# The last expert layer over expert-sorted tiles of each token's two experts, with the product of Silu and gate on GpSimd

**Profile.** How to read it: one execution, slowest core, us unless ns; L and a number is a source line. 1 busy time by engine, 2 the same in 40 slices (tenths; PEclk the granted TensorE clock), 3 DMA queues, 4 the chain that set the end, 5 groups by cost and what they waited for, 6 DMA issues and landing times.

```text
span 567.2 us, 9221 instructions
## 1 busy us (share of the span) xinstructions
PE 531.6 (94%) x3538; PEld 471.2 (83%) x3538; DVE 332.5 (59%) x825; ACT 221.9 (39%) x487; POOL 159.3 (28%) x122
## 2 busy tenths in 40 slices
PE   4999999999999999969889978999899999999996
PEld 2799999966999999748777657899776888888896
DVE  5946763565467634864556883045658555555553
ACT  1750003445500024556644578702665222233212
POOL 2507775400077707223521475100110000000000
PEclk9999999999999999989977989999999999999999
DMA  9100003000000033020000000000000000000002
GB/s 309 44 16 1 1 17 124 1 1 0 1 2 1 1 111 95 20 74 1 1 1 1 1 0 2 2 1 1 0 1 1 1 1 0 2 1 2 0 2 75
DMA packets 9051, 12.99 MB, mean 23 GB/s; under 512 B 2688, under 2 KB 6912, under 8 KB 8752
## 3 DMA queue, kind: packets, MB, share of 16 engines
q1 hardware_dynamic: 7248, 11.48, 6.0%
q10 hardware_dynamic: 1696, 0.72, 0.5%
q0 software_dynamic: 64, 0.20, 0.1%
HBM read 11.35 MB, written 1.05 MB: 22 GB/s over the span
## 4 chain that ended last, share of the span: by engine, by line
PE 85%; DVE 6%; ACT 5%; issue 1%; DMA 1%; ACTq 0%; DVEq 0%
PE bank L612 19%; PE bank L982 10%; PE bank L704 7%; PE bank L706 7%; PE bank L705 7%; PE bank L575 4%; PE bank L581 3%; PE bank L675 3%; PE bank L922 3%; PE bank L956 3%; PE bank L649 3%; PE bank L559 2%; PE bank L625 2%; DVE X_tm L1653 2%; PE bank L600 2%; ACT xn_tm L1126 1%
## 5 line engine op out<-in xcount | busy, mean ns | idle before, releaser
L439 POOL TENSOR_TENSOR ring<-band,pw 128x640 f32<-128x640 f32 x54 | 85.0, 1600 | 108.9 <-PE bank L612 91.8
L612 PE MATMUL bank<-ring,G 128*128 128x128 f32 x960 | 107.5, 275 | 0.0
L612 PEld LDWEIGHTS bank<-ring,G 128*128 128x128 f32 x960 | 107.4, 192 | 0.0
L1300 ACT ACTIVATE sil<-bank,b 128x512 f32<-128x512 f32 x64 | 43.6, 688 | 84.7 <-PE bank L706 84.7
L1770 DVE SCALAR_TENSOR_TENSOR act<-bank,b,sil 128x512 f32<-128x512 f32 x64 | 47.6, 750 | 34.1 <-ACT sil L1300 34.0
L439 DVE TENSOR_TENSOR ring<-band,pw 128x640 f32<-128x640 f32 x42 | 58.5, 1427 | 12.5 <-PE bank L612 12.5
L982 PEld LDWEIGHTS bank<-W,act 128*128 128x128 f32 x512 | 60.8, 192 | 2.6 <-issue 0.5
L982 PE MATMUL bank<-W,act 128*128 128x128 f32 x512 | 61.0, 275 | 0.0
L704 PE MATMUL bank<-xl,W1h 128*128 128x512 f32 x128 | 53.1, 415 | 0.0
L1780 DVE SCALAR_TENSOR_TENSOR X_tm<-bank,routing,X_tm 128x128 f32<-128x128 f32 x128 | 36.0, 344 | 28.1 <-PE bank L982 28.1
L705 PE MATMUL bank<-xh,W1l 128*128 128x512 f32 x128 | 50.6, 395 | 0.0
(11 more groups left out here) (225 smaller groups left out, 967.8 us busy)
## 6 DMA issues: line engine op xcount, KB each, us to landing
W1r<-in_W SPq DMA_DIRECT2D x8, 256.0 KB, 2.8
band<-in_band SPq DMA_DIRECT2D x4, 480.0 KB, 7.9
band<-in_band SPq DMA_DIRECT2D x1, 1920.0 KB, 7.5
W<-in_W SPq DMA_DIRECT2D x1, 1024.0 KB, 4.9
out<-fin SPq DMA_DIRECT2D x4, 256.0 KB, 2.2
x_in<-in_x SPq DMA_DIRECT2D x2, 256.0 KB, 3.6
x_in<-in_x ACTq DMA_DIRECT2D x2, 256.0 KB, 4.0
betw<-in_betw SPq DMA_DIRECT2D x1, 512.0 KB, 3.6
```

The costliest lines, as they stand in the source:

```text
L439: return eng.tensor_tensor(ring[:, (layer * NG + g) % RING].rearrange("p k (c w) -> p k c w", c=GC), band[:, g].unsqueeze(2).to_broadcast( ...
L612: ins = pe.matmul(p[:, i * P:(i + 1) * P], G[:, g, kh * B:kh * B + P], ring[:, (layer * NG + g) % RING, kh], start=(kh == 0), stop=(kh == ...
L1300: empties(act.activation(sil[:, n % 2, f], ps(key)[:], ACT.Silu, bias=b1[:, e, f:f + 1]), key)
```

**Starting point.**

- time, median of 2 runs: 569.05 us (568.8 to 569.3)
- the profiled execution's own time: 569.11 us
- its span: 567.2 us
- mean granted clock of TensorE: 0.982
- PE busy: 531.6 us (94%), 3538 instructions
- DVE busy: 332.5 us (59%), 825
- ACT busy: 221.9 us (39%), 487
- POOL busy: 159.3 us (28%), 122

**Reference program.**

```python
t = t + _L3_attn_ref(_ln_t(t), ...)
t = t + _L3_ffn_ref(_ln_t(t), ...)

def _L3_ffn_ref(x, Wg, bg, W1, b1, W2, b2):
    D, DFF, E, K = (128, 256, 8, 2)
    logits = jnp.einsum('bsd,de->bse', x, Wg) + bg
    topk_vals, topk_idx = jax.lax.top_k(logits, K)
    topk_w = jax.nn.softmax(topk_vals, axis=-1)
    one_hot = jax.nn.one_hot(topk_idx, n_experts, dtype=x.dtype)
    weights_per_expert = jnp.einsum('bske,bsk->bse', one_hot, topk_w)
    h = jnp.einsum('bsd,edf->bsef', x, W1) + b1
    a, g = jnp.split(h, 2, axis=-1)
    act = jax.nn.silu(a) * g
    expert_out = jnp.einsum('bsef,efd->bsed', act, W2) + b2
    return jnp.einsum('bse,bsed->bsd', weights_per_expert, expert_out)
```

**Modification.** The last expert layer computes only what the routing has chosen. The tokens are taken in two halves of 1024. For each half VectorE picks both experts of each token, TensorE counts with a triangular matrix and a matrix of ones which slot each choice gets when the choices are sorted by expert, each expert's slots begin at a multiple of 128, and GpSimd scatters the normalised rows (with token number, first expert and two weights behind them, `ROW` = 132 floats) by indirect DMA into those slots of a buffer in HBM, which SyncE loads back. 1024 tokens with two choices fill at most 23 tiles of 128 slots, so there are 46 tiles; empty slots hold a row number beyond the bounds and are not written. Each tile is turned, split, multiplied by the whole `W1` of its expert (chosen by an index read into a register on TensorE and VectorE), given its bias on VectorE, passed through Silu on ScalarE, multiplied by the gate on GpSimd, turned, multiplied by `W2`, weighted on ScalarE and scattered by GpSimd to `y_hbm`, from where SyncE loads the rows of both choices and VectorE adds them to `X_tm`. The attention of the second half is worked after the logits of the first, and the sends of the second half lie in the tile loop. The bias of the second projection is added as before.

```diff
-LAG = 8
-ACTS = LAG + 2
+ROW = P + 4
+NTH = NT // 2
+TILES = 2 * NTH + E8 - 1
+SLOTS = TILES * P
+BATCHES = -(-TILES // TPS)
+TURN_LAG, DOWN_LAG = 3, 5
+RING_X = 4
+SEND_FROM = 11
+EXP_AT = 4
+RANK_AT, BIAS_AT, FINISH_AT = 6, 12, 13
...
+def first_tile(batch):
+    return TILES * (batch // BATCHES) + TPS * (batch % BATCHES)
+def tiles_of(batch):
+    return min(TPS, TILES - TPS * (batch % BATCHES))
+def gathered_at(m):
+    return [q for q in range(2 * BATCHES) if max(0, first_tile(q) - 2) == m]
...
+            def load_rows(g):
+                sp.wait_ge(rows_sent[g], 16 * 2 * NTH)
+                for q in range(BATCHES):
+                    first, n = TPS * q, tiles_of(q)
+                    sp.dma_start(rows[g][:, first:first + n],
+                                 rows_hbm[g][P * first:P * (first + n)].rearrange("(j p) c -> p j c", p=P)).then_inc(rows_in[q], 16)
+            def load_y(g):
+                if g:
+                    sp.wait_ge(y_added, 2)
+                last = TILES * (g + 1) - 1
+                for i in range(4):
+                    sp.wait_ge(y_sent[(last - i) % 4], 16 * y_slot_uses(last - i))
+                for s in (2 * g, 2 * g + 1):
+                    for k in range(2):
+                        first = k * T + s * SEG
+                        i = TPS * (s % 2)
+                        sp.dma_start(y_in[:, k, i:i + TPS],
+                                     y_hbm[first:first + SEG].rearrange("(t p) c -> p t c", p=P)).then_inc(y_in_sem[s], 16)
+            def store(s):
+                wait(sp, emptied(("F", s)))
                 sp.dma_start(out[2 * s:2 * s + 2].rearrange("b c h w -> c b (h w)"),
                              fin[:, 2 * s:2 * s + 2].rearrange("p b h w -> p b (h w)")).then_inc(dma["out"], 16)
+            load_rows(0)
+            load_rows(1)
+            load_y(0)
+            store(0)
+            store(1)
+            load_y(1)
+            store(2)
+            store(3)
...
+            def send_row(g, k, t):
+                pool.indirect_dma_start(rows_hbm[g], bass.IndirectOffsetOnAxis(ap=slot[:, g, k, t:t + 1], axis=0),
+                                        xn_tm[:, NTH * g + t], None, bounds_check=SLOTS - 1,
+                                        oob_is_err=False).then_inc(rows_sent[g], 16)
+            def rows_ready(g):
+                for s in (2 * g, 2 * g + 1):
+                    wait(pool, normed(3, s))
+                pool.wait_ge(rows_weighted, g + 1)
+                pool.wait_ge(slotted, g + 1)
+            def send_y(m):
+                g, n = m // TILES, m % TILES
+                if n == 0:
+                    pool.wait_ge(rows_indexed, g + 1)
+                wait(pool, emptied(("yy", m)))
+                pool.indirect_dma_start(y_hbm, bass.IndirectOffsetOnAxis(ap=y_row[:, g, n:n + 1], axis=0),
+                                        ys[:, m % 4], None, bounds_check=2 * T - 1,
+                                        oob_is_err=False).then_inc(y_sent[m % 4], 16)
+            pool.wait_ge(tokens_numbered, 1)
+            pool.wait_ge(dma["pad"], 32)
+            rows_ready(0)
+            for k in range(2):
+                for t in range(NTH):
+                    send_row(0, k, t)
             wait(pool, filled(("qf", NJ - 1, NS - 1)))
             lay_biases(1, b2e)
-            low_half(3)
+            def gated_act(m):
+                pool.wait_ge(silu_done, m + 1)
+                if m >= 3:
+                    wait(pool, filled(("at", m - 3)))
+                pool.tensor_tensor(act_[:, m % 3], hb[:, m % 3, DFF:2 * DFF], sil[:, m % 3], ALU.mult).then_inc(act_done, 1)
+            for m in range(2 * TILES + DOWN_LAG + 1):
+                if m < 2 * TILES:
+                    gated_act(m)
+                if m > DOWN_LAG:
+                    send_y(m - DOWN_LAG - 1)
+                if m == SEND_FROM:
+                    rows_ready(1)
+                if SEND_FROM <= m < SEND_FROM + NTH:
+                    for k in range(2):
+                        send_row(1, k, m - SEND_FROM)
...
+            turn_out3(0)
+            turn_normed(2, 2)
+            attend(3)
+            turn_normed(2, 3)
+            project3(0)
+            values3(2)
+            turn_out3(1)
+            values3(3)
+            key_features(8)
+            project3(1)
+            key_features(9)
+            key_features(10)
             turn_normed(3, 0)
+            key_features(11)
+            key_features(12)
+            logits(1, 0)
+            key_features(13)
+            turn_normed(3, 1)
+            key_features(14)
+            key_features(15)
+            logits(1, 1)
+            query_features(2)
+            query_features(3)
+            rank(0)
+            for b in range(4, B):
+                contexts(b)
+                if b >= 5:
+                    attend(b - 1)
+            turn_out3(2)
             attend(B - 1)
             project3(2)
-            logits(1, 0)
             turn_out3(3)
-            turn_normed(3, 1)
+            project3(3)
+            for s in (2, 3):
+                turn_normed(3, s)
+                logits(1, s)
...
+            def gather(q):
+                g = q // BATCHES
+                key = ("xg", q)
                 p = bank_for(key)
+                pe.wait_ge(rows_in[q % BATCHES], 16 * (g + 1))
+                for i in range(tiles_of(q)):
+                    ins = pe.transpose(p[:, i * P:(i + 1) * P], rows[g][:, TPS * (q % BATCHES) + i, 0:P], ident[:])
+                fills(ins, key)
+            def up(m):
+                g, n = m // TILES, m % TILES
+                q = BATCHES * g + n // TPS
+                if n == 0:
+                    pe.wait_ge(placed, g + 1)
+                expert[m] = pe.value_load(tile_index[0:1, g, n:n + 1], min_val=0, max_val=E8 - 1)
+                if n % TPS == 0:
+                    wait(pe, emptied(("xg", q)))
+                key = ("h", m)
+                p = bank_for(key)
+                x = slice(n % TPS * P, (n % TPS + 1) * P)
+                wh = W1h[:, bass.ds(expert[m], 1)].rearrange("p a f -> p (a f)")
+                wl = W1l[:, bass.ds(expert[m], 1)].rearrange("p a f -> p (a f)")
+                fills(split_matmul(p[:], gh[:, q % RING_X, x], gl[:, q % RING_X, x], wh, wl), key)
...
+            def turn_act(m):
+                key = ("at", m)
+                p = bank_for(key)
+                pe.wait_ge(act_done, m + 1)
                 for f in range(2):
-                    wait(pe, emptied(("g", e, s, f)))
-                for i in range(TPS):
-                    for f in range(2):
-                        ins = pe.matmul(p[:, i * P:(i + 1) * P], act_[:, n % ACTS, f, i * P:(i + 1) * P], W2[:, e, f],
-                                        start=(f == 0), stop=(f == 1))
+                    ins = pe.transpose(p[:, f * P:(f + 1) * P], act_[:, m % 3, f * P:(f + 1) * P], ident[:])
...
+                    ins = pe.matmul(p[:, 0:P], actT[:, m % 3, f], W2[:, bass.ds(expert[m], 1), f].rearrange("p a c -> p (a c)"),
+                                    start=(f == 0), stop=(f == 1))
...
+                    gather(q)
+                if m < 2 * TILES:
+                    up(m)
+                if TURN_LAG <= m < 2 * TILES + TURN_LAG:
+                    turn_act(m - TURN_LAG)
+                if m >= DOWN_LAG:
+                    down(m - DOWN_LAG)
+                if m == RANK_AT:
+                    rank(1)
+                if m == BIAS_AT:
+                    turn_weights(1)
+                    expert_biases(1)
+                if m == TILES + FINISH_AT:
+                    turn_back(0)
+                    turn_back(1)
+            turn_back(2)
+            turn_back(3)
...
+            def gathered_high(q):
+                key = ("xg", q)
+                wait(act, filled(key))
+                n = tiles_of(q) * P
+                copy(gh[:, q % RING_X, 0:n], ps(key)[:, 0:n]).then_inc(high_taken, 1)
+            def silu(m):
+                wait(act, emptied(("h", m)))
+                if m >= 3:
+                    act.wait_ge(act_done, m - 2)
+                act.activation(sil[:, m % 3], hb[:, m % 3, 0:DFF], ACT.Silu).then_inc(silu_done, 1)
+            def turned_act(m):
+                key = ("at", m)
+                wait(act, filled(key))
+                if m >= 3:
+                    wait(act, filled(("yy", m - 3)))
+                empties(copy(actT[:, m % 3], ps(key)[:, 0:2 * P].rearrange("p (f t) -> p f t", f=2)), key)
+            def scaled_y(m):
+                g, n = m // TILES, m % TILES
+                key = ("yy", m)
+                if n == 0:
+                    act.wait_ge(rows_indexed, g + 1)
+                wait(act, filled(key))
+                if m >= 4:
+                    act.wait_ge(y_sent[m % 4], 16 * y_slot_uses(m - 4))
+                empties(act.activation(ys[:, m % 4], ps(key)[:, 0:P], ACT.Copy, scale=y_weight[:, g, n:n + 1]), key)
+            def finished(s):
```

(205 more changed lines are left out.)

419 lines of the change are left out of this document (233 added, 186 removed).

**Outcome.** The kernel now needs 1.5% more time.

The changed kernel takes 577.65 us (575.56 to 579.74, two runs), against 569.05 us before: a ratio of 1.0146, with a 95% interval of 1.0074 to 1.0218. It is slower by about 1.5%: no change at all lies outside the interval, a loss of 2% inside it.

A forecast was written before the change was run, and what follows sets the result against it. The prediction gave GpSimd the most work in the tile loop, with TensorE no longer bounding: loop start 430 us, plus 101 us of loop, plus 15 us of end, make 546 us, range 522 to 582.

The forecast's parts named there:

- TensorE's share falls from 147 to 58 us and it no longer bounds: Last expert layer: 46 tiles at about 1.26 us of TensorE replace 32 steps of 4.59 us, so TensorE stops bounding.
- GpSimd needs 1.8 us a tile, 101 us in all: Tile loop: product and 1.1 us scatter for 46 tiles make 83 us, 16 second-half sends add 18 us.
- The loop starts at 430 us: Before the tile loop: first-half routing, sends, reload and all second-half attention delay its start from near 402 to 430 us.
- 13 to 15 us behind the last product: Kernel's end: scatters' landing, reload of y, two sums, turn back and store take 13 to 15 us, against 6.7 before.
- Idle stretches could lower TensorE's clock: Tile loop: a lowered clock could make a tile cost TensorE up to 2.5 us, so that it bounds again.
- At 1.7 us a scatter the kernel ends at 583 us: Tile loop, strongest case against the forecast: 62 dear scatters add 37 us; slower had chance 0.21 overall.

**Why the prediction was wrong.**

The prediction was that the kernel ends at 546 us and is faster by 4%; it took 577.65 us and is slower by 1.5%. The time lies inside the range of 522 to 582 us.

**Main cause.** The change takes the last expert layer off TensorE, which needed 147 us for it, and puts it on GpSimd, one queue that carries 46 products (0.75 us each), 46 scatters (1.01 us) and 16 row sends (0.98 us), with 13.1 us of gaps ahead of the DMAs: 109.9 us, in a loop of 132.8 us from the first product to the last scatter. That saves only 22.8 us of the stage's length, where the forecast had the loop at 101 us, and the loop begins 26.4 us later and the end behind it is 7.1 us longer, both nearly as forecast: 33.5 us lost against 22.8 us saved. With the product alone put back on VectorE, where it takes 0.418 us, the kernel took 563.76 us, 1% faster than before; with the scatters replaced by plain stores of SyncE it took 555.57 us; with the second half's routing left out 565.32 us, and with its sends left out too 542.33 us. All four are below the 568 to 569 us of the kernel before; the last three are single executions, and the 565.32 us is below it by no more than that kernel's own runs differ.

**"TensorE's share falls from 147 to 58 us and it no longer bounds": right in kind, low in size.** A matmul of 128 columns in f32 shows as two entries of 0.111 us, so `W2` takes four entries a tile, not two, and by these entries a tile costs TensorE an estimated 1.48 us, 68 us in all. With the product on VectorE twelve products followed each other at 1.63 us on average, with TensorE busy for 17.38 of 18 us. It did not matter here, since GpSimd takes 1.94 us.

**"GpSimd needs 1.8 us a tile, 101 us in all": the term that missed.** The guesses were close one by one: the scatter 1.01 us for 1.1, the product 0.75 for 0.65, and 1.94 us a tile with the gap of 0.17 us. Queued work comes to 109.9 us, 9 us more than forecast; the forecast had no term for the 13.1 us of gaps. The step that failed is that this sum was taken for the length of the loop. GpSimd also waits, for 22.9 us of it:

- 11.4 us in the first twelve tiles, where VectorE, TensorE and ScalarE work the second half's routing between tiles; with that routing left out the first eleven spacings fell from 30.0 to 18.5 us, the loop from 132.8 to 120.5 us and the kernel to 565.32 us. The prediction priced the routing only for the first half, ahead of the loop.
- 4.4 us between the halves. The last send starts at 496.9 us and lands 2.3 us later, the load back takes 3.0 us more, and TensorE waited 11.6 us in all for these rows, with the first half's last two tiles behind this wait in its program. How much of the 4.4 us these two tiles, 1.94 us each on GpSimd, would have covered in another order, no run shows. With the sends gone too, the kernel fell by another 23.0 us: 20.4 us for eight spacings of 1.94 instead of 4.49 us, 4.3 us for this wait, less 3.0 us that the expert biases took now that no send covered them; the other 1.3 us lie in the spacing behind the wait (0.6 us) and outside the tiles. For a DMA issued from GpSimd the Trainium skill (page "DMA: Bandwidth & Descriptors", section "Anatomy of one DMA — SWDGE (gpsimd) path") fits a fixed 2.0 us each; the trace has a median of 2.3 us to landing for 64 KB, and agrees.
- The other 7 us are the filling of the loop and single waits; no run isolates them.

So 546 + 9 + 23 us is, but for rounding, the profiled span of 577.9 us; the start was 1.2 us later and the end 1.2 us shorter than in the sum.

**"The loop starts at 430 us": right.** The first product starts at 431.25 us. About 3 us of the delay is not the reordered attention, which the prediction had in mind: a 3.64 us pass of GpSimd holds up VectorE's last layer norm, and from the start of that norm's four passes to the first gather it was 8.75 to 8.80 us in four profiles with this overlap, and 5.36 us with the pass moved ahead. Another 2 to 3 us show in this profile alone: in three other kernels with the same overlap the first product started at 428.1 to 429.0 us, and from 380 to 400 us the granted clock was 0.87 here and 0.99 to 1.00 there. No run separates the rest, the attention, the first half's routing and its 16 sends, which took GpSimd from 397.8 to 418.1 us.

**"13 to 15 us behind the last product": right as a term of the sum.** From the last scatter to the end of the span it is 13.8 us. From the last product it is 22.7 us, since seven scatters stand behind it; the sum had these in GpSimd's share.

**"Idle stretches could lower TensorE's clock": it fell, and it did not bound.** The clock was 0.78 from 428 to 464 us and 0.50 in the wait between the halves. But the two longest of the first eleven spacings, 3.91 us from 434.66 us on and 4.05 us from 449.64 us on, fell where the clock was full and TensorE had idle time (columns: window, its length, then PE, PEld, DVE, ACT, POOL busy us, PEclk, DMA share, GB/s):

```profile
434.00:438.00 4.00, 2.48 (x12) 1.52 (x10) 2.98 (x10) 0.42 (x1) 0.73 (x1) 1.00 0.00 0
...
450.00:454.00 4.00, 2.64 (x15) 1.80 (x15) 3.09 (x10) 0.89 (x4) 1.67 (x3) 1.00 0.03 9
```

And with the second half's routing left out the clock was 0.91 from 428 to 448 us, and from the seventh tile on the spacing was GpSimd's 1.94 us with nothing but its gaps. That the lower clock cost nothing at all in the shorter spacings is not shown.

**"At 1.7 us a scatter the kernel ends at 583 us": not what happened.** The scatter was cheaper than this, 1.01 us (and 583 us lay outside the stated range, which ended at 582). The slower outcome came by GpSimd's waits, 22.9 us of them, which the forecast had given no price.

**What to carry to other kernels.**

Taking work off the bounding engine moves the bound: add up the queue of every engine that receives some, gaps and the preparation of the next half included, and don't take the longest queue for the length of the loop, since in-order engines also wait for one another. Give the elementwise step to the engine that does it fastest among those with room, here VectorE at 0.418 us against GpSimd's 0.750 us, and start the sends of a second half so early that their landing and reload are over when the first half runs out, or put the wait for them behind the last work that does not need them.

**What the runs showed of the hardware.**

Four normalising passes of VectorE (128x128 in f32, from SBUF to SBUF) took 5.09 us beside a 128x2048 pass of GpSimd and ended 0.1 us behind it; with only that pass moved they took 1.11 us. The Trainium skill (page "SBUF — State Buffer", section "Who interferes with whom") says that VectorE's `tensor_scalar` in its two-port mode and GpSimd share a pair of ports and that the loser is blocked for a whole instruction; the two runs agree with that.

An indirect DMA of 128 rows held GpSimd for 0.97 to 1.01 us whether a row had 512 or 528 bytes, and back to back they came every 1.28 us. Two scatters beside VectorE's additions of two SBUF operands, from 531.6 to 535.0 us, took 1.27 us.
